# Per-head attention of layer 0 as row-tiled float32 score matmuls, two heads at a time, and a key row summed on VectorE

### Which function is being tuned?

```python
# layer 0: 8 heads of 64 channels, eps 1e-5
x_norm = group_norm(x, gamma, beta)                 # 32 groups
q, k, v = split(einsum('bchw,oc->bohw', x_norm, w_qkv) + b_qkv)   # (B, 8, 64, 1024) each
attn = softmax(einsum('bhcn,bhcm->bhnm', q, k) * 64 ** -0.5, axis=-1)
out = einsum('bhnm,bhcm->bhcn', attn, v)
x = x + einsum('bchw,oc->bohw', out, w_proj) + b_proj
# layer 1: one head of 512 channels, eps 1e-6
hn = group_norm(x, gn_gamma, gn_beta)
q, k, v = conv1x1(hn, q_w, q_b), conv1x1(hn, k_w, k_b), conv1x1(hn, v_w, v_b)
attn = softmax(einsum('bci,bcj->bij', q, k) * 512 ** -0.5, axis=-1)
x = x + conv1x1(einsum('bcj,bij->bci', v, attn), proj_w, proj_b)
```

### What does the change do?

The two heads of a pair now go side by side. A slot is one block of 128 positions for both heads, two units. Their scores are float32 matmuls of unsplit q and k over 64 rows each, the first head on the lower row half of the array and the second on the upper, issued in turn into the two score buffers; no low parts of q and k are made and k is no longer doubled by DMA. The scores of slot d+1 are issued as one burst at the head of slot d, then follow the transposes of the slot's two units with fills between and behind them, and in every second slot the product with v. That product has, for a group of two slots, 16 float32 matmuls of 256 columns (8 for each head, on two column halves) where it had 8 of 512; the half bursts in the last pair are gone, and the two parts need no addition on VectorE, only a copy on ScalarE. ScalarE copies all transposed blocks of the first unit of a slot, VectorE all of the second. k and q of the next pair are filled as 12 matmuls at once, in slot 0 and the slots with odd number up to 21 of 32 (0 to 31), and output projections one per slot in slots 6 to 29. The key row of layer 1 is summed over channel tiles on VectorE, in six passes over 1024 columns, and TensorE only adds up its 128 rows, with 4 matmuls for an image in place of 24.

```diff
-def pv_of(u):
-
-    g, i = u // GRP - 1, u % GRP
-    if g < 0 or i != 1 and (i != 3 or whole_burst(g)):
-        return None
-    return g, range(MT) if whole_burst(g) else range(MT // 2 * (i // 2), MT // 2 * (i // 2 + 1))
-
-
-def joined_at(u):
-
-    g = u // GRP - 1
-    if g >= 0 and whole_burst(g) and u % GRP == 2:
-        return g
-    if g >= 1 and not whole_burst(g - 1) and u % GRP == 0:
-        return g - 1
-    return None
-
-
-def spread_fills():
-
-
-    at = [[] for _ in range(UNITS)]
+def pv_of(d):
+
+    return d // 2 - 1 if d % 2 == 0 and d >= 2 else None
+
+
+def place(u):
+
+    return u % 2 * 2 + u // 2 % 2
+
+
+def slot_fills():
+
+
+
+    between, behind = ([[] for _ in range(SLOTS)] for _ in range(2))
+    for p in range(PAIRS - 1):
+        for n in range(NH * KT):
+            d = PAIR_SLOTS * (p + 1) - 2 + n
+            between[d].append(Fill("o", p, n // KT, n % KT, 0, 3, 1 - d % 2))
     for p in range(1, PAIRS):
-        u = (p - 1) * BLK
-        first = ((u - 2, 0, 4), (u - 1, 4, 8), (u, 8, 12)) if p > 1 else ((0, 0, 6), (1, 6, 12))
         for n, (kind, h) in enumerate((("k", 0), ("k", 1), ("q", 0), ("q", 1))):
-            parts = first if n == 0 else [(u + GRP * n - 2 + i, 4 * i, 4 * i + 4) for i in range(3)]
-            for unit, lo, hi in parts:
-                at[unit].append(Fill(kind, p, h, 0, lo, hi, 0 if (p, n) == (1, 0) else 1))
-    for p in range(PAIRS - 1):
-        u = (p + 1) * BLK
-        places = (((6, 0), (7, 0), (10, 0), (11, 0), (14, 0), (15, 0), (18, 0), (19, 0)),
-                  ((6, 0), (7, 0), (10, 0), (11, 0), (14, 0), (15, 0), (18, 1), (20, 1)),
-                  ((8, 1), (10, 1), (12, 1), (14, 1)))[p]
-        for n, (i, bank) in enumerate(places):
-            n += NH * KT - len(places)
-            at[u + i].append(Fill("o", p, n // KT, n % KT, 0, 3, bank))
-    at[U_MEAN].append(Fill("g", 0, 0, 0, 0, 1, 0))
-    at[U_VAR].append(Fill("g", 0, 0, 1, 0, 1, 0))
-    return at
-
-
-FILLS = spread_fills()
+            d = max(PAIR_SLOTS * (p - 1) + 2 * n - 1, 0)
+            first = 0 if between[d] else KT
+            if first:
+                between[d].append(Fill(kind, p, h, 0, 0, first, 1))
+            behind[d].append(Fill(kind, p, h, 0, first, 3 * KT, 1))
+    behind[U_MEAN // 2].append(Fill("g", 0, 0, 0, 0, 1, 0))
+    behind[U_VAR // 2].append(Fill("g", 0, 0, 1, 0, 1, 0))
+    return between, behind
+
+
+BETWEEN, BEHIND = slot_fills()
...
-            def scores0(b, u, ahead=0):
-
-                p, i = divmod(u, BLK)
-                head, m = i // MT, i % MT
-                if i == 0:
-                    pe.wait_ge(k_dup, b * (64 * PAIRS) + (ahead * PAIRS + p) * 64 + 64)
-                    if p > 0:
-                        k, n = half_bank(b, "q", p, 1)
-                        pe.wait_ge(o_free[k], n + 1)
-                unit = s_unit(b, ahead * S_BATCH + u)
-                if u == 0:
-                    s_take(s_unit(b, ahead * S_BATCH + 1))
-                dst = s_take(unit)
-                q = q_of[p % 2][head]
+            def scores0(b, d, ahead=0):
+
+                p, m = divmod(d, PAIR_SLOTS)
+                if m == 0 and p > 0:
+                    for kind in "kq":
+                        for h in range(NH):
+                            k, n = half_bank(b, kind, p, h)
+                            pe.wait_ge(o_free[k], n + 1)
+                units = [s_unit(b, ahead * S_BATCH + 2 * d + e) for e in range(2)]
+                dsts = [s_take(unit) for unit in units]
                 for h in range(NH):
-                    for l, k in enumerate((kh_of[p % 2][head], kl_of[p % 2][head])):
-                        last = mm(dst[:, h * HALF:(h + 1) * HALF], q[:, m * P:(m + 1) * P],
-                                  k[:, h * HALF:(h + 1) * HALF], start=l == 0, stop=l == 1)
-                last.then_inc(s_ready[unit[0]], 1)
+                    last = [mm(dsts[e][:, h * HALF:(h + 1) * HALF], q_of[p % 2][own[e], m * P:(m + 1) * P],
+                               k_of[p % 2][own[e], h * HALF:(h + 1) * HALF], start=True, stop=True)
+                            for e in range(2)]
+                for e in range(2):
+                    last[e].then_inc(s_ready[e], 1)
...
-            def pv0(b, g, blocks):
-
-                p, head, h = group_of(g)
+            def pv0(b, g):
+
                 k, n = pv_bank(b, g)
-                if blocks[0] == 0:
-                    pe.wait_ge(o_free[k], n)
-                ch = (2 * p + head) * HD
-                for half in range(2):
-                    if MT // 2 * half in blocks:
-                        pe.wait_ge(t_free[half], b * T_BATCH + GRP * g + GRP + 1)
-                        for m in range(MT // 2 * half, MT // 2 * (half + 1)):
-                            last = mm(ops[k][own[m % 2], :], v32[:, m, ch:ch + HD], pts[g % 2][:, m, :],
-                                      start=m < 2, stop=m >= MT - 2)
-                if blocks[-1] == MT - 1:
-                    last.then_inc(o_ready[k], 1)
+                pe.wait_ge(o_free[k], n)
+                for m in range(MT):
+                    if m % (MT // 2) == 0:
+                        pe.wait_ge(t_free[m // (MT // 2)], b * T_BATCH + GRP * g + GRP + 1)
+                    for e in range(2):
+                        ch = (2 * (g // 4) + e) * HD
+                        last = mm(ops[k][own[e], 0:QUARTER], v32[:, m, ch:ch + HD],
+                                  pts[g % 2][:, m, e * QUARTER:(e + 1) * QUARTER], start=m == 0, stop=m == MT - 1)
+                last.then_inc(o_ready[k], 1)
...
             scores0(0, 0)
-            scores0(0, 1)
             for b in range(B):
                 last_batch = b == B - 1
-                for u in range(UNITS):
-                    if u + 2 < UNITS:
-                        scores0(b, u + 2)
-                    transposes(b * T_BATCH + u, att(b, u), u)
-                    if pv_of(u) is not None:
-                        pv0(b, *pv_of(u))
-                    for f in fills(b, u):
+                for d in range(SLOTS):
+                    if d + 1 < SLOTS:
+                        scores0(b, d + 1)
+                    transposes(b * T_BATCH + 2 * d, att(b, 2 * d), 2 * d)
+                    for f in BETWEEN[d]:
                         fill(b, f)
-                for n in range(2):
-                    pe.wait_ge(wp_in[n], b * 32 + 32)
+                    transposes(b * T_BATCH + 2 * d + 1, att(b, 2 * d + 1), 2 * d + 1)
+                    for f in behind(b, d):
+                        fill(b, f)
+                    if pv_of(d) is not None:
+                        pv0(b, pv_of(d))
+                pe.wait_ge(wp_in[1], b * 32 + 32)
                 for j in range(2):
-                    last_projection(b, 0, j, PAIRS - 2)
-                pv0(b, GROUPS0 - 1, range(MT))
-                for j in range(2):
-                    last_projection(b, 0, j, PAIRS - 1)
+                    last_projection(b, 0, j)
+                pv0(b, GROUPS0 - 1)
...
-                    split_mm(tps[h][:], cut(tw, 0, P), cut(xn, h * HALF, (h + 1) * HALF)).then_inc(t_ready[h], 1)
+                    pe.wait_ge(t_sum, (b + 1) * T_STEPS)
+                    for l in range(2):
+                        last = mm(tps[h][:], ones_r[:], t_row[:, l, h * HALF:(h + 1) * HALF], start=l == 0, stop=l == 1)
+                    last.then_inc(t_ready[h], 1)
+                pe.wait_ge(m_in[1], b * 16 + 16)
                 v_units([s_unit(b, S_V1 + n) for n in range(MT // 2)], wbig[1])
...
-            def p_out(t, i, buf):
-
-                act.wait_ge(t_ready[0], t + 1)
-                nc.scalar.activation(pts[buf][:, 0:4, i % GRP * P:(i % GRP + 1) * P],
-                                     tps[0][:].rearrange("p (m n) -> p m n", m=4),
-                                     ACT.Identity, bias=0.0).then_inc(t_free[0], 1)
+                                     accum_out=rsum[:, i // GRP % 2, col:col + 1]).then_inc(s_free[unit[0]], 1)
+
+            def p_out(t, u):
+
+                col = place(u) * P
+                for h in range(2):
+                    act.wait_ge(t_ready[h], t + 1)
+                    nc.scalar.activation(pts[u // GRP % 2][:, 4 * h:4 * h + 4, col:col + P],
+                                         tps[h][:].rearrange("p (m n) -> p m n", m=4),
+                                         ACT.Identity, bias=0.0).then_inc(t_free[h], 1)
...
+                for d in range(SLOTS):
+                    for f in BEHIND[d - 1] if d > 0 else ():
+                        if f.kind in "kq":
                             fill_hi(b, f)
-                    if joined_at(u) is not None:
-                        move(b, joined_at(u))
-                    p_out(tn + u, u, u // GRP % 2)
-                    if u + 2 < UNITS:
-                        exp(u + 2, m + u + 2, att(b, u + 2), tn + u + 1)
-                    if 0 <= u - U_VALUE - 1 < KT and not last_batch:
```

(188 more changed lines are left out.)

148 lines of the change are left out of this document (43 added, 105 removed).

### Where does the old version spend its time?

The page is one execution under the profiler, slowest core; times in us unless marked ns, Lnnn a source line. Parts: engine busy times, 40 slices in busy tenths (PEclk is TensorE's granted clock), DMA queues, the critical chain, the costliest instruction groups (busy, mean ns, idle before and its releaser), DMA issues.

```text
span 3418.4 us, 43355 instructions
## 1 busy us (share of the span) xinstructions
PE 3359.1 (98%) x17224; PEld 2541.7 (74%) x17224; DVE 2033.8 (59%) x2887; ACT 1504.0 (44%) x2363; POOL 609.3 (18%) x411
## 2 busy tenths in 40 slices
PE   8999999999999999999999999999999999999989
PEld 6776887668876688766887678876787667877668
DVE  5576347773577735776357753677436774377643
ACT  1555226552265522654236631466225562256521
POOL 0134002330022300323003320033101340012300
PEclk8999999999999999999999999999999999999999
DMA  8232113240233303223033220322203222132110
GB/s 310 80 80 89 61 50 108 72 136 13 77 95 85 109 13 105 75 81 118 7 111 85 69 108 13 111 81 68 105 16 112 77 71 103 41 99 62 31 47 32
DMA packets 97688, 273.80 MB, mean 80 GB/s; under 512 B 28880, under 2 KB 39376, under 8 KB 87248
## 3 DMA queue, kind: packets, MB, share of 16 engines
q1 hardware_dynamic: 97488, 271.02, 25.2%
HBM read 205.68 MB, written 29.66 MB: 69 GB/s over the span
## 4 chain that ended last, share of the span: by engine, by line
PE 88%; DVE 6%; issue 3%; ACT 2%; DMA 1%; POOL 0%; SPq 0%; POOLq 0%; DVEq 0%; ACTq 0%
PE ops L601 19%; PE sps L645 13%; PE sps L681 13%; PE tps L691 13%; PE ops L706 12%; PE sps L601 8%; PE tps L601 4%; PE sps L615 2%; DVE nmax L1185 2%; PE sps L746 2%; PE sps L587 1%; ACT pr L916 1%; PE tps L580 1%; DVE pt L1199 1%; DVE xa L1270 1%
## 5 line engine op out<-in xcount | busy, mean ns | idle before, releaser
L916 ACT ACTIVATE pr<-sps,nmax 128x1024 f32<-128x1024 f32 x576 | 643.4, 1117 | 617.0 <-DVE nmax L1185 318.3
L1185 DVE TENSOR_REDUCE nmax<-sps 128x1 f32<-128x1024 f32 x512 | 624.4, 1221 | 143.0 <-PE sps L681 137.0
L691 PE MATMUL tps<-idn,pr 128*128 128x128 f32 x4608 | 604.6, 273 | 16.0 <-DVE p_even L1191 4.7
L691 PEld LDWEIGHTS tps<-idn,pr 128*128 128x128 f32 x4608 | 535.0, 140 | 108.7 <-issue 16.1
L1449 POOL TENSOR_TENSOR kq<-osum,rb 64x512 fp32r<-64x512 f32 x64 | 98.3, 1537 | 1999.6 <-DVE osum L1215 1999.6
L601 PE MATMUL sps<-kq,xn 128*128 128x512 f32 x1536 | 362.8, 393 | 0.0
L601 PE MATMUL ops<-xn,wqk 128*128 128x512 f32 x1152 | 334.5, 413 | 0.6 <-DMA wqk<-wqk_split 0.6
L601 PEld LDWEIGHTS sps<-kq,xn 128*128 128x128 f32 x1536 | 284.8, 188 | 57.3
L681 PE MATMUL sps<-kb,qb 128*128 128x512 f32 x1024 | 288.3, 403 | 0.0
L681 PE MATMUL sps<-kq 128*128 128x512 f32 x1024 | 282.1, 398 | 3.1 <-ACT pr L916 1.7
L601 PE MATMUL ops<-pt,v 128*128 128x256 f32 (+1 forms) x1536 | 271.4, 337 | 0.0
(11 more groups left out here) (133 smaller groups left out, 4191.6 us busy)
## 6 DMA issues: line engine op xcount, KB each, us to landing
rb<-inverse_sums SPq DMA_DIRECT2D x144, 256.0 KB, 3.9
pt<-m_split SPq DMA_DIRECT2D x16, 2048.0 KB, 10.4
wqk<-wqk_split SPq DMA_DIRECT2D x31, 1024.0 KB, 6.6
kq<-kq SPq DMA_DIRECT2D x64, 256.0 KB, 4.1
y<-in_x SPq DMA_DIRECT2D x8, 2048.0 KB, 8.2
kb<-kb SPq DMA_DIRECT2D x64, 256.0 KB, 3.9
out_x<-y SPq DMA_DIRECT2D x64, 256.0 KB, 2.0
wp<-wp_split SPq DMA_DIRECT2D x30, 512.0 KB, 4.2
```

The costliest lines, as they stand in the source:

```text
L691: last = nc.tensor.transpose(tps[h][:, j * P:(j + 1) * P], pr[:, i % 2, (4 * h + j) * P:(4 * h + j + 1) * P], idn[:])
L916: nc.scalar.activation(pr[:, i % 2, :], sps[unit[0]][:], ACT.Exp, bias=nmax[:, i % 4:i % 4 + 1], accum_out=rsum[:, i // GRP % 2, i % GRP:i ...
L1185: op.tensor_reduce(out=nmax[:, i % 4:i % 4 + 1], in_=src[:], axis=AX.X, op=ALU.max, negate=True).then_inc(maxed, 1)
```

### How long did it take before?

| | |
|---|---|
| time, median of 3 runs | 3421.39 us (3420.34 to 3423.39) |
| profiled execution | 3420.28 us, span 3418.4 us |
| TensorE matmul busy | 3359.1 us (98%) |
| VectorE busy | 2033.8 us (59%) |
| ScalarE busy | 1504.0 us (44%) |
| GpSimd busy | 609.3 us (18%) |
| chain that ended last | PE 88%, DVE 6%, issue 3%, ACT 2%, DMA 1% |
| granted TensorE clock, mean | 0.993 |

### What did the forecast say?

TensorE was taken to set the time in layer 0 (88% of the chain). Terms -25 -20 +58 +15 +51 gave +79 us, about 3500; with stalls overlapping, 3490 us was predicted, range 3380 to 3570, slower 0.67.

### Faster or slower?

Change in run time: +0.61%.

| | before | after |
|---|---|---|
| time, median | 3421.39 us (5 runs) | 3440.23 us (5 runs, 3440.14 to 3449.38) |
| ratio to before | 1 | 1.0061, 95% interval 1.0047 to 1.0076 |
| profiled execution, span | 3418.4 us | 3447.2 us |

The kernel became slower by 19 us, 0.6%.

A forecast was written before the change was run, and what follows sets the result against it.

The forecast's parts named there:

- The key row: Layer 1 key row: 20 matmuls saved, 4.6 us, traded for a stall of about 4 us behind six VectorE passes; counted as nothing.
- The stall: Odd slots of the last pair: 1.6 us of waiting for both score buffers, 4 times in each of 8 images, 51 us lost.
- without gaps: Layer 0 on TensorE: scores, transposes and product with v follow without a gap, so work leaving VectorE and DMA gains nothing.
- faster scores: Layer 0 scores on TensorE: 1.8 us per slot against 1.9 before, 0.1 in each of 256 slots, 25 us saved.
- fills in one piece: Projection matmuls filling TensorE between other work, issued in one piece: may save 20 us.
- changes of tiling: TensorE array: three more changes in two slots, 128 times, at about 0.15 us each, 58 us lost.
- the product in shorter instructions: Product with v on TensorE, in 32 shorter instructions: may lose 15 us.

### Why was the prediction wrong in size and right in direction?

**The outcome.** The change was 19 us slower (3440.2 against 3421.4 us, ratio 1.0061), where 3490 us was forecast, with 3380 to 3570 as range. It is the difference of two parts, each measured alone; their ratios multiply to 1.0080, which agrees with 1.0061 within the intervals of some 0.0015 on each. With the key row on VectorE alone the kernel took 3381.5 us against 3415.1 (34 us faster). With the heads side by side alone it took 3480.6 against 3415.1 (65 us slower). The main cause of the second is that TensorE stalls before a score burst behind four slots that hold no product with v (23, 25, 27 and 29 of 0 to 31), until ScalarE has freed both score buffers: with half of the product with v moved into those slots, and the projections that depend on it one slot later, the changed kernel went from a ratio of 1.0061 to 0.9946, 39 us. The other 26 of the 65 us no run isolates; attention in the cured kernel was still 1.6 us per image longer than before, the moved projections left out.

**The key row: the step that failed.** The forecast set the 20 matmuls saved per image (4.6 us) against a stall of about 4 us behind the VectorE passes, and so counted nothing. The saving was right: the row fell from 5.44 to 0.90 us on TensorE. The stall did not come. The forecast gives six passes of some 1.2 us for it, but no row of what VectorE and TensorE do at that time. The passes began when the keys did (2051.14 and 2051.19 us in the changed kernel), were over 7.0 us later, and VectorE then stood 2.6 us waiting for the first keys. This one term is 34 us of the 50 us between forecast and result. VectorE's timeline of the kernel before would have shown it: 9.56 us without work behind the normalization, for passes that the forecast itself put at some 7 us.

**The stall: right, cause and size.** The forecast said that two copies and two exponentials, with half a transpose ahead of them, need 3.9 us between two score bursts that take both buffers, that the odd slots of the last pair hold 2.3 us, and that 1.6 us are lost four times per image, 51 us. The trace shows 3.9 us from the end of a burst to the end of the second exponential, 2.4 us of work in the slot, and a wait of 1.45 us four times per image, 46 us. (The first of the four, slot 23, still belongs to the third pair; in the last pair the stall stands behind 25, 27 and 29.) It was readable ahead of time because the chain's parts (0.60 and 1.12 us each) stand in the profile before and the order of the slots in the diff.

**Waits of the kernel before that went away: left out.** The forecast took TensorE to be without gaps, and expected nothing from the work that leaves VectorE. Over an image's attention TensorE stood 3.4 us before, 3.1 of them for VectorE in several small places: 0.84 and 0.78 us ahead of the statistics matmuls, 0.61 us at the start, 0.47 us and less elsewhere. After, those are gone, and 8.1 us stand there, 5.8 of them the four stalls, 0.9 one more before the second burst of an image, 1.4 behind copies of ScalarE. The net is 4.6 us per image, 37 us, less than the 51 of the stall alone. Whether the small waits went because VectorE has less to do or because the order of the work is another, no run separates.

**Scores, tiling changes and fills: near in sum, wrong in parts.** The forecast had 25 us for faster scores, 20 us for fills in one piece, 58 us against them for changes of tiling and 15 us for the product in shorter instructions, +28 us. Attention's work grew by 7.0 - 4.6 = 2.4 us per image, some 19 us. That the sum came near is luck, as its terms did not. Scores and fills gained nothing: a slot's scores took 1.92 us and not 1.8, the first matmuls of a burst included, against 3.79 us for four units before. The 1.9 us from which the forecast took its gain is not in the rows that it names; bursts of the kernel before with no product ahead took 0.91 to 0.93 us, 1.82 to 1.86 for two units. 12 fills and 6 of the projection took 4.47 us against 4.39. The product in shorter instructions took 3.61 against 3.59 us, 2 to 3 us in all and not 15. Eight float32 instructions for two heads side by side cost as much as eight float32r ones over all rows. The Trainium skill ("FP8 and Floating Point Precision", TensorE Precision Notes) says that true FP32 makes 4 passes through the array. An estimate from it: a slot's 4 matmuls are 16 passes of 512 columns, in two lanes 8, which is no gain if each of the 8 float32r matmuls before counts as one pass; 1.92 against 1.90 us agrees.

**The price of a change of tiling: too low, but paid less often.** The forecast took 0.15 us per change from the transposes ahead of the product with v. Cutting the score bursts of 16 slots in two cost 0.40 us for each cut, which is one change into the row tiling and one out: 0.20 us for the half burst that starts anew and 0.17 us for the transposes ahead of it. The Trainium skill ("TensorEngine Tiling (Array Packing)", Key Properties) says that a change of tiling mode, unlike a change of tile, drains the engine; the run agrees that a change costs, with those numbers, and does not show whether by a drain. The forecast charged three changes more in two slots, 0.45 us; the trace of the whole change shows only 0.12 us more for the four groups of transposes and 0.05 us more for the scores. Part of the difference is in the rows. Before, sixteen score matmuls in four bursts took 3.79 us, where two bursts of eight in one piece, at 1.81, would take 3.62: 0.17 us of starts fell away. And if a start costs 0.20 us, the eight instructions of a slot's scores run in 1.72 us behind it (an estimate from 1.92 less 0.20), 0.09 less than the 1.81: the stream did become faster, and the start took it back.

### What carries over to other kernels?

When a change joins two short bursts that share a pair of buffers into one, add up what must happen between two of them on the other engines (here 3.9 us: copy, copy, exponential, exponential) and look for the emptiest stretch of the bottleneck engine, not the mean: here 2.4 us stood against it in four slots of 32, and moving half of the product with v into those slots gave back 39 of the 65 us that the heads side by side had cost. A term of a forecast that says "the other engine will be late" is read from that engine's timeline in the stage in question; here that engine had 9.56 us free, and the small part of the change was the part that paid. And when a cure brings nothing, look at its waits before the theory is dropped: the product with v in halves alone left the kernel at a ratio of 1.0074, since it took 46 us of waiting away and made a new wait of 3.46 us per image behind a group that it had itself delayed.

### What did the runs show of the hardware that was not expected?

Two float32 matmul streams on two row halves, into different score buffers, run side by side: eight instructions of 512 columns took 1.92 us where each alone shows 0.62 us. Against a burst of eight, a burst of four took 1.06 us and not 0.96, so that one more start of a row-tiled burst cost 0.20 us, besides 0.17 us for the transposes in front of it. With the product with v in halves, and the projections not yet moved, 3.46 us of idle TensorE per image were followed by 3.4 us at a granted clock of 1.2 GHz, in which a half product with v took 3.17 us in place of 1.88; the shorter waits of 1.45 us in the last pair of the changed kernel were not followed by a fall of the clock, which was 1.00 of full speed from 1960 to 2020 us.
